# Attention and expert kernel: the division placed ahead of the residual in two steps, and the second expert step's statistics placed one group earlier, in tiles of their own

### What does this kernel compute?

```python
h = tok_ref(x, y, ...)                       # 128 x 128 x 128, gradient of a soft alignment
h = h + attn_ref(layernorm(h), ...)          # rows of 128, 8 heads of 16
h = h + ffn_ref(layernorm(h), ...)           # 8 experts

def attn_ref(inputs, ...):
    xn = layer_norm(layer_norm(inputs, ln1_g, ln1_b), ln2_g, ln2_b)
    q, k, v = split(xn @ W_qkv.T)
    ac = einsum('bhqd,bhkd->bhqk', q + pos_bias_u, k)
    bd = rel_shift(einsum('bhqd,khd->bhqk', q + pos_bias_v, p))
    attn = softmax((ac + bd) / sqrt(16))
    out = einsum('bhqk,bhkd->bqhd', attn, v)
    return out @ W_out.T + b_out

def ffn_ref(x, ...):                         # x is a layer norm of h
    mu, var = mean(x), var(x)                # a second norm on top of it
    normed = (x - mu) / sqrt(var + 1e-5) * ln_g + ln_b
    x_attn = normed @ attn_w.T + attn_b + x
    y = gelu(x_attn @ fc1.T + fc1_b) @ fc2.T + fc2_b      # 8 experts, 2 parts of the batch
    return gelu(y @ next_w.T + next_b)
```

### What was edited?

In steps 0 and 4 of a group VectorE's `divide` now stands ahead of `residual`. The statistics of the second expert step (`moments_again(1)`) go from step 2 of the last group to step 6 of the group before, and its second factor (`second_norm(1)`) from step 5 to step 1 of the last group. They have their own tiles `mv1` and `rs1`, so GpSimd's power operations no longer wait for the first factors' transfer; those operations and the transfers of rows and factors are placed earlier too.

```diff
+        mv1 = sb("mv3b", [128, GB, 2])
+        rs1 = sb("rs3b", [128, 2, GB])
 # SyncE
                     def put_factors(k):
                         sp.wait_ge(s_po3, 2 * k + 2)
-                        sp.dma_start(c_dram[k % 2, :, :], rs3[:, 1, :]).then_inc(s_cp, 16)
+                        sp.dma_start(c_dram[k, :, :], (rs3, rs1)[k][:, 1, :]).then_inc(s_cp, 16)
...
                             if isinstance(g, int) and g == NG - 3:
                                 if b == 6:
                                     rows_again(0)
+                                if b == 7:
+                                    rows_again(1)
                             if isinstance(g, int) and g == NG - 1:
...
-                                if b == 7:
+                                if b == 5:
                                     put_factors(1)
                             if isinstance(g, int) and g == NG - 2:
...
-                                if b == 6:
-                                    rows_again(1)
 # GpSimd
                     def powers_again(i):
                         pool.wait_ge(s_pi3, i + 1)
-                        if i == 3:
-                            pool.wait_ge(s_cp, 16)
-                        pool.tensor_tensor(rs3[:, i % 2, :], pw3[:, i % 2, :], mhalf[:, :], ALU.pow).then_inc(s_po3, 1)
+                        pool.tensor_tensor((rs3, rs1)[i // 2][:, i % 2, :], pw3[:, i % 2, :], mhalf[:, :], ALU.pow).then_inc(s_po3, 1)
...
-                            if isinstance(g, int) and g == NG - 2 and b in (3, 5):
+                            if isinstance(g, int) and g == NG - 2 and b in (3, 5, 7):
                                 powers_again((b - 3) // 2)
-                            if isinstance(g, int) and g == NG - 1 and b in (4, 6):
-                                powers_again(2 + (b - 4) // 2)
+                            if isinstance(g, int) and g == NG - 1 and b == 3:
+                                powers_again(3)
 # VectorE
                     def moments_again(k):
                         v.wait_ge(s_hn[k], 16)
+                        found = (mv3, mv1)[k]
...
+                        if k:
+                            v.wait_ge(s_po3, 2 * k)
-                        v.tensor_scalar(pw3[:, 0, :], mv3[:, :, 1], 1e-5, None, ALU.add).then_inc(s_pi3, 1)
+                        v.tensor_scalar(pw3[:, 0, :], found[:, :, 1], 1e-5, None, ALU.add).then_inc(s_pi3, 1)
...
-                            if earlier and b == 0:
-                                residual(g - 1, 1 - s, 0)
                             if more_2 and b in (1, 2):
                                 norm_h(g + 2, s, b - 1)
-                            if earlier and b == 4:
-                                residual(g - 1, 1 - s, 1)
                             if more_2 and b in (6, 7):
                                 norm_y(g + 2, b - 6)
                             if b:
                                 divide(g, b - 1)
                             elif earlier:
                                 divide(g - 1, GB - 1)
+                            if earlier and b in (0, 4):
+                                residual(g - 1, 1 - s, b // 4)
                             if more_2 and b in (3, 4):
                                 scale_h(g + 2, s, b - 3)
...
                                 if b == 5:
                                     rows_once()
+                                if b == 6:
+                                    moments_again(1)
                             if isinstance(g, int) and g == NG - 1:
-                                if b == 2:
-                                    moments_again(1)
-                                if b == 5:
+                                if b == 1:
                                     second_norm(1)
 # experts, VectorE
-                    first_norm(1, 1)
+                    first_norm(1, 1, mv1, rs1)
```

More of the change, by code:

```diff
@@ L1358, in moments_again @@
                         for b in range(GB):
-                            last = v.bn_aggr(mv3[:, b, :], st3[:, b, :])
+                            last = v.bn_aggr(found[:, b, :], st3[:, b, :])
                         link_again(last)
-                        v.tensor_scalar(pw3[:, 0, :], mv3[:, :, 1], 1e-5, None, ALU.add).then_inc(s_pi3, 1)
+                        if k:
+                            v.wait_ge(s_po3, 2 * k)
+                        v.tensor_scalar(pw3[:, 0, :], found[:, :, 1], 1e-5, None, ALU.add).then_inc(s_pi3, 1)
                     def second_norm(k):
                         v.wait_ge(s_po3, 2 * k + 1)
-                        link_again(v.tensor_tensor(rr3[:, 0, :], mv3[:, :, 1], rs3[:, 0, :], ALU.mult))
-                        link_again(v.tensor_tensor(rr3[:, 1, :], rr3[:, 0, :], rs3[:, 0, :], ALU.mult))
+                        found, first = (mv3, mv1)[k], (rs3, rs1)[k]
+                        link_again(v.tensor_tensor(rr3[:, 0, :], found[:, :, 1], first[:, 0, :], ALU.mult))
+                        link_again(v.tensor_tensor(rr3[:, 1, :], rr3[:, 0, :], first[:, 0, :], ALU.mult))
                         v.tensor_scalar(pw3[:, 1, :], rr3[:, 1, :], 1e-5, None, ALU.add).then_inc(s_pi3, 1)
@@ L1663, in moments, with first_norm @@
                         v.tensor_scalar(pw3[:, 1, :], rr3[:, 1, :], 1e-5, None, ALU.add).then_inc(s_pi3, 1)
-                    def first_norm(k, s):
+                    def first_norm(k, s, found, first):
                         v.wait_ge(s_tp, k)
                         for b in range(GB):
-                            last = v.tensor_scalar(XF[:, b, :], Hn[s][:, b, :], mv3[:, b, 0:1], rs3[:, 0, b:b + 1], ALU.subtract, ALU.mult)
+                            last = v.tensor_scalar(XF[:, b, :], Hn[s][:, b, :], found[:, b, 0:1], first[:, 0, b:b + 1], ALU.subtract, ALU.mult)
                         last.then_inc(s_nf, 1)
@@ L1704, in step @@
                         if not last_two:
-                            first_norm(k + 2, s)
+                            first_norm(k + 2, s, mv3, rs3)
                         if more:
```

### What did one profiled run look like?

One profiled execution on the slowest core, in us unless ns is written; L12 is line 12 of the kernel. 1 busy time (PEld: TensorE's weight loads), 2 busy tenths in 40 slices (PEclk: granted clock), 3 DMA queues, 4 the chain that ended last, 5 costly groups with the idle time before them and its releaser, 6 DMA issues. The chain is left out here.

```text
span 1437.1 us, 22913 instructions
## 1 busy us (share of the span) xinstructions
PE 1110.3 (77%) x7819; PEld 629.9 (44%) x7819; DVE 1069.9 (74%) x2550; ACT 738.9 (51%) x1104; POOL 468.8 (33%) x303
## 2 busy tenths in 40 slices
PE   5687788700003789889888889888989799999998
PEld 2333333300002355555555555556656444444443
DVE  4899999989996477787787787788787555555541
ACT  5434233300001577777777777777876244444443
POOL 0000000000002366666766666666665311111110
PEclk9999899955555699999999999999999899999999
DMA  4211211024434478898888888898889444444431
GB/s 126 60 59 81 95 59 59 0 88 175 168 126 135 138 229 233 253 266 256 239 256 254 243 245 243 248 267 251 248 263 277 148 132 148 147 150 146 149 122 52
DMA packets 215714, 245.64 MB, mean 171 GB/s; under 512 B 15566, under 2 KB 197326, under 8 KB 214094
## 3 DMA queue, kind: packets, MB, share of 16 engines
q1 hardware_dynamic: 215629, 244.48, 54.9%
HBM read 134.75 MB, written 105.50 MB: 167 GB/s over the span
## 5 line engine op out<-in xcount | busy, mean ns | idle before, releaser
L863 POOL TENSOR_TENSOR S_all<-S_all,mx 128x1024 f32<-128x1024 f32 x128 | 242.7, 1896 | 235.3 <-DVE mx L1329 235.3
L1325 DVE TENSOR_TENSOR S_all<-bank,BD 128x1024 f32<-128x1024 f32 x128 | 156.3, 1221 | 58.0 <-PE bank L973 54.4
L973 PE MATMUL bank<-KTm,QU 32*128 32x256 f32 x1024 | 181.6, 427 | 22.8 <-PE bank L973 20.8
L1183 ACT ACTIVATE FS<-bank 128x1024 f32<-128x1024 f32 x128 | 145.4, 1136 | 98.5 <-PE bank L973 97.0
L973 PE MATMUL bank<-Pm,QV 32*128 32x256 f32 x1024 | 184.7, 434 | 4.7 <-DVE S_all L1325 2.4
L1329 DVE TENSOR_REDUCE mx<-S_all 128x8 f32<-128x1024 f32 x128 | 156.2, 1220 | 4.4
L1632 ACT ACTIVATE HG<-bank,c 128x512 f32<-128x512 f32 x128 | 87.7, 686 | 124.3 <-PE bank L1571 121.1
L835 POOL MEMSET mhalf<- 128x8 f32 x1 | 0.1, 104 | 444.3 <-POOLq L190 444.3
L1189 ACT ACTIVATE PT<-bank 128x1024 f32<-128x1024 f32 x128 | 131.0, 1024 | 27.0 <-PE bank L1025 23.4
L1025 PE MATMUL bank<-ident,S_all 128*128 128x128 f32 x1024 | 138.0, 278 | 4.7 <-POOL S_all L863 4.6
L1025 PEld LDWEIGHTS bank<-ident,S_all 128*128 128x128 f32 x1024 | 115.3, 142 | 42.4 <-issue 41.7
(11 more groups left out here) (201 smaller groups left out, 2308.1 us busy)
## 6 DMA issues: line engine op xcount, KB each, us to landing
f_dram<-FS SPq DMA_DIRECT2D x128, 516.0 KB, 4.4
BD<-f_dram SPq DMA_DIRECT2D x128, 512.0 KB, 5.6
Hr<-h_dram SPq DMA_DIRECT2D x32, 512.0 KB, 5.7
kk_dram<-KK SPq DMA_DIRECT2D x6, 2056.0 KB, 6.3
KK<-kk_dram SPq DMA_DIRECT2D x6, 2056.0 KB, 9.2
h_dram<-late SPq DMA_DIRECT2D x16, 512.0 KB, 3.6
Hx<-h_dram SPq DMA_DIRECT2D x16, 512.0 KB, 6.1
h_dram<-Hr SPq DMA_DIRECT2D x16, 512.0 KB, 6.8
```

The lines of the kernel that those rows point to most:

```text
L863: pool.tensor_tensor(S[b % 4][:, :, :], S[b % 4][:, :, :], mx[:, b % 4, :].unsqueeze(2).to_broadcast([128, HEADS, N]), ALU.subtract).then_ ...
L973: return pe.matmul(bank[:, 2 * r * N:2 * (r + 1) * N], left[rows, :], right[rows, :, :], start=True, stop=True)
L1183: act.activation(FS[b % 4][:, :, 1:N + 1, :].rearrange("p a c z -> p a z c"), psum[0][:, :].rearrange("p (a z c) -> p a z c", a=HEADS // 2 ...
L1325: v.tensor_tensor(S[b % 4][:, :, :].rearrange("p (a z) k -> p a z k", z=2), psum[1][:, :].rearrange("p (a z k) -> p a z k", a=HEADS // 2, ...
```

### How fast was the old version?

| what | value |
|---|---|
| median of 3 runs | 1440.14 us (1439.57 to 1442.39) |
| profiled execution, its time and its span | 1438.92 us, 1437.1 us |
| busy over the span: PE, DVE, ACT, POOL | 77%, 74%, 51%, 33% |
| busy in 800 to 840 us (a middle part of attention): PE, DVE, ACT, POOL | 35.69, 31.97, 30.54, 25.89 us |
| busy in 1080 to 1120 us: PE, DVE, ACT, POOL | 33.90, 32.28, 24.09, 19.68 us |
| busy in 1120 to 1150 us: PE, DVE, ACT, POOL | 22.97, 15.59, 9.37, 8.71 us |

### What was predicted before the run?

TensorE was taken as nearly full, 35.7 us of work in 40 in a middle group. Terms 0.5 + 2.4 + 0.8 - 1.2 - 0.5 + 0.8 = 2.8 us less gave 1437.3, with the tail 1437.1 us, range 1433.5 to 1440.3.

### What happened to the run time?

New time over old: 0.997, so close to no change.

The changed kernel takes 1435.28 us (median of 15 runs, 1433.19 to 1439.45) against 1440.17 us (15 runs, 1438.16 to 1444.52) of the kernel before: 4.9 us less by the medians, a ratio of 0.997 with a 95% interval of 0.996 to 0.998, that is 2.9 to 5.8 us.

The account below looks back on a forecast made before the run.

Parts of the forecast that it names:

- The division ahead of the residual gives at most 1.5 us: Middle groups, step 4: weighted sum starts about 0.6 us earlier, mostly given back; 0 to 1.5 us together, likeliest 0.5.
- Without the statistics the chain comes 2.4 us earlier: Last group: without the statistics on VectorE, addition, maximum and centring come about 2.4 us earlier; TensorE stood 1.79 us.
- The second factor out of step 5 gives 0.8 us, and costs 1.2 us in step 1: Last group: moving the second factor later gives back 0.8 us; its small operations beside GpSimd's centring cost about 1.2 us.
- Statistics in the group before cost 0.5 us for good: Step 6 of the group before the last: statistics delay its centring some 1.9 us, 0.5 us reaching TensorE for good.
- A steadier clock of TensorE gives 0.8 us: TensorE's clock, no place named: being steadier may give 0.5 to 1 us, entered in the sum as 0.8.

### Why was the prediction right on the side and the place, and too small in size?

The main cause: in the last attention group the statistics of the second expert step no longer take VectorE up for 3.9 us while the scores that TensorE computed in step 2 lie ready to be added; TensorE had stood 1.79 us for that addition, and its granted clock had fallen behind the stall. With 3.5 us of unread work put back on VectorE at that spot, and all the rest of the change in place, the kernel took 1440.44 us, a ratio of 0.9994 to the kernel before (0.9983 to 1.0005), where the change without it has 0.997 (0.996 to 0.998). The prediction named this as the largest term. It forecast 1437.1 us; measured were 1435.28, 4.9 us less than before where about 3 had been forecast.

Less than two thirds of those 3.9 us were the statistics' own work. Their last operation, on 128x8 numbers, stood beside an addition of GpSimd and took 1.62 us; one group earlier it takes 0.17 us, and all of the statistics 2.45 us. It is 1.60 to 1.63 us in the four traces that have the statistics in step 2 of the last group, and 0.17 us in the four that have them in step 6 of the group before. Without these 1.45 us the stall of 1.79 us would have been some 0.3 us, by an estimate from these rows. By this estimate most of the stall came from the overlap with GpSimd's addition, which the prediction did not see; it is not shown by a run, since none took that overlap away and left the statistics in step 2.

- *The division ahead of the residual gives at most 1.5 us.* It gave no gain alone: 1441.84 us against 1441.62 for the kernel before measured beside it, between 0.7 us less and 3.0 us more, and 40.1 us a group stayed 40.1. The reason given, that the lead ends at the transpose two steps on, holds in the trace. In a middle group TensorE's wait for the division in step 4 fell from 0.79 to 0.19 us, and the transpose of step 6 took up 0.47 us of waiting for GpSimd's centring, which follows VectorE's maximum of step 5; VectorE's work up to there had only changed its order.
- *Without the statistics the chain comes 2.4 us earlier.* From the transposes of step 3 to those of step 4 it was 6.58 us and is 4.17, 2.4 us less.
- *The second factor out of step 5 gives 0.8 us, and costs 1.2 us in step 1.* From step 6 to 7 it is 0.7 us less (4.82 to 4.12), from step 2 to 3 1.1 us more (3.75 to 4.82). With the factor left where it was and the statistics moved, the kernel took 1437.92 us against 1441.62 (1.0 to 5.0 us less), so this move is not what the gain rests on.
- *Statistics in the group before cost 0.5 us for good.* They delay the first transposes of the last group by 0.9 us, and by step 2 this is gone (0.15 us early): TensorE had stood there 0.89 us for GpSimd, behind an addition of VectorE that waited 1.14 us for a transfer. In the changed kernel that addition no longer waits for a transfer, since the 0.5 MB of rows for the second expert step are read earlier, and with this transfer alone moved the transposes of step 2 come 0.85 us earlier. The prediction had no term for it.
- *A steadier clock of TensorE gives 0.8 us.* This is the term that was mis-sized. In the trace of before the granted clock, from 1.00, was 0.83 and 0.82 in the two stretches after the stall of step 3 and 0.70 after that of step 6; the transposes of steps 4 and 7 took 1.94 us each in place of 1.07. After the change it was 1.00 throughout the group. From step 4 to 5 this is 1.3 us, and from step 7 to the last residual 0.9 us, 2.2 us in all. That this is the clock is seen where unread matmuls in TensorE's waits held it at 1.00 and the order of work was left as before: the same two stretches took 4.11 and 8.18 us, as in the changed kernel, against 5.45 and 9.06 before. The forecast had counted the stall, and priced the slower work behind it at a third of what the rows of the same trace showed.

From trace to trace the terms are: +0.9 and back, +0.9 at step 3 against before, then -2.4, -1.3, -0.7 and -0.9, which is 4.4 us, against 4.9 us (2.9 to 5.8) in the times.

What stays open is how the gain divides over many executions. The clock's fall differs from one execution to the next: the tail from the group before to the last residual took 81.0 us in the kernel before and 82.7 us with only the division ahead of the residual, and with the statistics alone moved the clock fell in two places where it did not in the changed kernel (79.4 against 76.6 us). Extra matmuls in TensorE's waits held it at 1.00 without any change of order and took 1438.80 us against 1441.62, a ratio of 0.9988 whose interval reaches 1.0, so that its price over the runs is not fixed closer than 0 to 3.5 us. Nor is it settled whether the earlier transfer, which took two waits of VectorE away and gave a lead of 0.96 us up to step 4, has a part in the gain together with the rest; alone it changed nothing (1441.12 against 1440.51 us).

The order of the division may still have a part through the clock. The mean granted clock of a whole execution was 0.914 or more in 11 of 15 executions of the changed kernel, and the four others are its four longest. It was that high in 3 of 35 and 4 of 23 executions of the kernel before, in none of 12 with the statistics and the factor moved and the order left (1438.23 us against 1441.62, 0.7 to 4.5 us less), and in 7 of 12 with the unread matmuls. Which part of the change keeps the clock up, and where in the program, was not tested; the intervals of the whole change and of the change without the new order overlap.

### What carries over to other kernels?

An order changed within one engine's queue moves only what is read from that engine before the reordered work is done; follow the lead forward to the next place where the same engine's total feeds another, since there it ends (here two steps on, at GpSimd's centring). Small preparatory work for a later stage is best put where the critical engine has slack in the next two or three steps, and not where a result lies ready: here 3.9 us of VectorE in one step cost 2.4 us, and in the group before the same statistics delayed the next group by 0.9 us, which was gone two steps on. Look also at what the other engines do at that spot: 1.45 of the 3.9 us were one small operation that stood beside a long one of GpSimd. When pricing a stall of TensorE, add the slower work behind it from the same trace.

### What did the runs show of the hardware that had not been expected?

- The clock fell after short stalls. In the kernel before TensorE had stood 1.79 us (to 1115.72 us), 0.29 us and 0.89 us (to 1119.04 us), with full-speed work between; the granted clock was 1.00 up to 1118 us and 0.50 from 1119 us, and eight transposes took 1.94 us in place of 1.07. In the changed kernel single waits of 0.57 to 1.29 us in the same group left it at 1.00. The waits alone don't decide it: with the statistics and the factor moved and the order left, the same waits of 0.89 us ahead of the transposes of steps 3 and 4 were followed by a fall to 0.50 from 1122 us. The Trainium skill, "TensorE: Matmul & The Clock Gate", section "What's actually happening", says that the array's clock is gated by how busy the engine has recently been, at 1.2 or 2.4 GHz; a stretch at a granted 0.50, seen with the order alone changed between 1120 and 1125 us, is the lower of these levels, and the falls named here follow idle time, as by that rule.
- The clock at the change of stages is worth nearly as much as that within the last group. From the last residual to the end of the span it is 294.6 us before and 294.9 us after, where the first four matmuls of the experts take 3.75 us, and 292.5 us in the two traces where the same code takes 1.95 us for them: with the unread matmuls, and with the statistics and the factor moved and the order left. In four more traces it is 293.5 to 293.8 us.
- A small VectorE operation waits for GpSimd's large one. In the kernel before the product of two tiles of 128x8 took 1.64 us, from 1126.84 to 1128.48 us, while GpSimd's centring ran from 1126.56 to 1128.46; the next one of the same form took 0.17 us:

```profile
1126.56 1.90 POOL L863 TENSOR_TENSOR S_all<-S_all,mx 128x1024 f32<-128x1024 f32 x1 [3.24 <-DVE mx L1329]
...
1128.51 0.17 DVE L1366 TENSOR_TENSOR rr<-rr,rs 128x8 f32<-128x8 f32 x1
```

  In the changed kernel the same product stands in step 1, beside the centring again (from 1111.10 us), and takes 1.64 us from 1111.37. The Trainium skill, "SBUF — State Buffer", section "SBUF: two separate sides", has it that VectorE operations with two inputs in SBUF and GpSimd operations that read it hold one pair of ports exclusively and for their whole length; the trace agrees, since the product ends 0.02 us after the centring. In the six other traces it ends within 0.02 us of the centring too. The last operation of the statistics, with one tile of 128x8 as input, does the same beside GpSimd's addition of 128x1024: from 1112.92 to 1114.54 us, GpSimd's from 1112.15 to 1114.51. In these traces such an operation costs what is left of GpSimd's.
